# A two-layer attention kernel: GpSimd's bias and split after the last xn_mid tile, and the first row maxima at step 2 in place of step 4

## The edit

At the change of layers the first turn's row maxima run at steps 2 to 7, not 4 to 9, on all engines; the turning of the first group's maxima moves with them from step 8 to step 6, and waits there until the residual of batch 3, which reads the same PSUM bank, is done. GpSimd, in that turn, waits until VectorE has written all four xn_mid tiles of batch 3 before it adds the bias to x of batch 0 and splits the second half of q and k; it used to go on right behind its reciprocal standard deviation.

```diff
-        FIRST_MAXIMA = 4
+        FIRST_MAXIMA = 2
@@ GpSimd, turn
                 if pre is not None:
-                    if not first(pre):
+                    if first(pre):
+
+                        pool.wait_ge(xn_ready[1].sem, xn_ready[1].at(B - 1, NT))
+                    else:
                         split(pre, 0)
                     plus_bias(1, pre)
                     split(pre, 1)
@@ TensorE, turn_max
                 elif g == 1:
                     pe.wait_ge(max_row_ready.sem, max_row_ready.at(b, 1))
+                else:
+                    pe.wait_ge(x_ready[0].sem, x_ready[0].at(B - 1, 2))
                 for n in range(NT):
```

## The computation

```python
# layer 0
xn = ln(x);  q, k, v = xn @ Wq + bq, xn @ Wk + bk + mask, (xn @ Wv + bv) * mask
q = softmax(q.reshape(b, t, h, dh), axis=-1);  k = softmax(k.reshape(b, t, h, dh), axis=1)
y = einsum('bnhd,bhdl->bnhl', q, einsum('bnhd,bnhl->bhdl', k, v)).reshape(b, t, d)
x = x + silu(ln(y) * (1 + scale) + shift) @ W_out + b_out
# layer 1
xn = ln(x);  q, k, v = xn @ q_w + q_b, xn @ k_w + k_b, (xn @ v_w + v_b) * mask
att = softmax(einsum('bnhl,bmhl->bnmh', q, k) + mask_term, axis=2)
y = einsum('bnmh,bmhl->bnhl', att, v).reshape(b, t, d)
x = x + silu(ln(y) * (1 + scale) + shift) @ out_w + out_b
```

## Baseline

| what | before |
|---|---|
| time, median of 3 runs | 430.88 us (430.8 to 432.12) |
| profiled execution: its own time | 432.13 us |
| profiled execution: span | 430.3 us |
| TensorE busy | 393.4 us (91%) |
| VectorE busy | 323.3 us (75%) |
| ScalarE busy | 245.7 us (57%) |
| GpSimd busy | 89.9 us (21%) |
| chain that ended last, by engine | PE 62%, DVE 21%, ACT 6%, issue 6%, POOL 3%, DMA 1% |
| mean granted TensorE clock | 0.988 of full speed |

### One profiled run, no edit

One profiled execution on the slowest core, in us unless ns is written; L12 is line 12 of the kernel. 1 busy time (PEld: TensorE's weight loads), 2 busy tenths in 40 slices (PEclk: granted clock), 3 DMA queues, 4 the chain that ended last, 5 costly groups with the idle time before them and its releaser, 6 DMA issues.

```text
span 430.3 us, 6494 instructions
## 1 busy us (share of the span) xinstructions
PE 393.4 (91%) x1944; PEld 180.1 (42%) x1944; DVE 323.3 (75%) x694; ACT 245.7 (57%) x431; POOL 89.9 (21%) x82
## 2 busy tenths in 40 slices
PE   6988989899958999999989999988999998899996
PEld 2465564744725223334323434523334532233334
DVE  3888979897377896767888877789878786978123
ACT  1242635415522157776667887577797667667742
POOL 2963031230351010252011242101134100100010
PEclk9989999999999999999999999999999999989999
DMA  7930001000464020257220235620036622000101
GB/s 232 373 108 2 24 0 24 2 1 0 157 190 157 15 75 2 75 163 209 75 75 2 76 126 171 196 76 0 0 118 195 187 65 76 1 2 1 51 0 49
DMA packets 25768, 36.08 MB, mean 84 GB/s; under 512 B 2120, under 2 KB 21000, under 8 KB 25744
## 3 DMA queue, kind: packets, MB, share of 16 engines
q1 hardware_dynamic: 25744, 35.79, 26.9%
HBM read 20.96 MB, written 14.69 MB: 83 GB/s over the span
## 4 chain that ended last, share of the span: by engine, by line
PE 62%; DVE 21%; ACT 6%; issue 6%; POOL 3%; DMA 1%; DVEq 0%; ACTq 0%; SPq 0%; POOLq 0%
PE ps L1327 13%; PE ps L1151 11%; PE ps L1311 10%; PE ps L1282 10%; DVE row_max L963 8%; PE ps L1137 4%; PE ps L1122 3%; PE ps L1145 2%; DVE stats L775 2%; PE ps L1197 2%; ACT probs L653 2%; POOL rstd L469 2%; PE ps L1341 2%; DVE xn_in L798 2%; DVE xn_mid L798 1%
## 5 line engine op out<-in xcount | busy, mean ns | idle before, releaser
L963 DVE TENSOR_REDUCE row_max<-ps 128x1 f32<-128x512 f32 x256 | 167.6, 686 | 45.1 <-PE ps L1282 44.4
L653 ACT ACTIVATE probs<-ps 128x512 f32<-128x512 f32 x256 | 142.2, 594 | 63.0 <-PE ps L1311 62.2
L1282 PE MATMUL ps<-k_stack,q_stack 99*128 99x512 bf16 x256 | 98.3, 384 | 7.7 <-DVE row_max L963 5.8
L1311 PE MATMUL ps<-q_stack,k_stack 101*128 101x512 bf16 x256 | 96.5, 383 | 5.0 <-ACT probs L653 5.0
L1327 PE MATMUL ps<-probs,v 128*32 128x512 f32 x512 | 70.9, 611 | 0.0
L1311 PEld LDWEIGHTS ps<-q_stack,k_stack 101*128 101x128 bf16 x256 | 24.6, 98 | 67.0 <-ACT probs L653 34.5
L1282 PEld LDWEIGHTS ps<-k_stack,q_stack 99*128 99x128 bf16 x256 | 25.0, 98 | 55.5 <-DVE row_max L963 38.0
L467 POOL TENSOR_TENSOR var_eps<-mean_var,eps_col 128x4 f32<-128x4 f32 x15 | 3.0, 199 | 175.7 <-DVE mean_var L782 175.7
L1151 PE MATMUL ps<-w_out,tanh_h 128*128 128x256 f32 x128 | 30.6, 380 | 0.2
L481 POOL TENSOR_TENSOR qk_rest<-qk,qk_part 128x1024 f32<-128x1024 f32 x8 | 17.1, 2134 | 57.2 <-ACT qk_part L568 57.2
L1151 PE MATMUL ps<-w_qv,xn_t 128*128 128x512 f32 x64 | 28.8, 592 | 0.0
(11 more groups left out here) (113 smaller groups left out, 502.3 us busy)
## 6 DMA issues: line engine op xcount, KB each, us to landing
scratch<-qk_part SPq DMA_DIRECT2D x16, 384.0 KB, 2.9
q_stack<-scratch SPq DMA_DIRECT2D x16, 384.0 KB
k_stack<-scratch SPq DMA_DIRECT2D x16, 384.0 KB
scratch<-qk_part SPq DMA_DIRECT2D x16, 256.0 KB, 2.5
scratch<-qk_part SPq DMA_DIRECT2D x16, 128.0 KB, 1.8
x<-in_x SPq DMA_DIRECT2D x1, 1536.0 KB, 13.2
out<-x SPq DMA_DIRECT2D x3, 512.0 KB, 3.6
mask_wide<-in_mask_BxSx_fk SPq DMA_DIRECT2D x4, 256.0 KB, 3.1
```

Source lines behind the costliest of these rows:

```text
L653: nc.scalar.activation(probs[:, s % PROBS, hh, :], ps[:, SCORES + u % 3, :], ACT.Exp).then_inc(probs_ready.sem, 1)
L963: nc.vector.tensor_reduce(row_max[:, g, n, m:m + 1], ps[:, MAXIMA + i % 2, :], AX.X, ALU.max).then_inc(a_read.sem, 1)
L1282: mm(ps[:, MAXIMA + i % 2, :], q_stack[0:K_MAX, h, n * P:(n + 1) * P], k_stack[0:K_MAX, h, :], start=True, stop=True).then_inc(a_ps.sem, 1)
L1311: mm(ps[:, SCORES + u % 3, :], k_stack[0:K_EXP, g * HG + hh, m * P:(m + 1) * P], q_stack[0:K_EXP, g * HG + hh, :], start=True, stop=True). ...
```

## A guess before measuring

VectorE's fixed order at the change of layers was taken as the bound; 4.9 us less for eight fewer maxima, less some 0.4 for later transposes, gave a 4.5 us gain: 426.4 us, range 424.3 to 430.0.

## Timing with the edit

The kernel now needs 0.53% less time.

| what | before | after |
|---|---|---|
| median of 16 runs each | 432.11 us (430.8 to 435.05) | 429.86 us (428.8 to 431.5) |
| ratio after / before | | 0.9947, 95% interval 0.993 to 0.9963 |
| profiled execution: its own time | 432.13 us | 429.76 us |
| profiled execution: span | 430.3 us | 428.0 us |
| TensorE busy | 393.4 us | 391.5 us |

The kernel is 0.53% faster: 2.3 us, where 4.5 us was forecast. Medians are over all runs; the ratios leave out runs in a slower state of the chip, of which there is one, 434.67 us, in the third experiment. These are the lines of the changed kernel that answer to the earlier trace rows (timeline: start us, us, engine, line, operation).

The account below looks back on a forecast made before the run.

Parts of the forecast that it names:

- This term: Behind silu and residual at the change of layers: eight row maxima fewer are left, 4.9 us less.
- The step that failed: Transposes of batch 3's xn_mid tiles: end up to 1 us later, TensorE first waiting for the stack; some 0.4 us in the sum.
- strongest way to a slower time: TensorE stands at the stack's load, projections queued, clock falling; slips exceed what eight reads save: 433 us; chance of slower 0.11.
- Its first sentence: Change of layers: VectorE's fixed order sets the end; norm, silu, residual and 24 row maxima precede batch 0's attention.
- The step on GpSimd's wait: Norm of batch 3: GpSimd's wait for the xn_mid tiles takes about 3.6 us out of it.
- with slack: GpSimd's split at the change of layers: ends perhaps 1.3 us later, with slack.

Follow-up runs that it names:

- the third experiment: Against the changed kernel, GpSimd's wait for the xn_mid tiles was removed, leaving only the early row maxima; 429.87 us, ratio 0.9932 to the kernel before.

## Afterwards

### Why the forecast went the right way and had the size wrong

The changed kernel took 429.86 us for 432.11 us, a ratio of 0.9947 (0.993 to 0.9963), within the range; the forecast was 426.4 us, a gain of 4.5 us, twice what came. That the time is 3.5 us over the forecast has two parts: 2.2 us of gain that did not come, and 1.2 us by which the kernel before took longer in sixteen runs than in the three (430.88 us) that the forecast started from.

Times below are counted from the start of VectorE's instruction that writes batch 3's attention output in layer 0 (`y`); "transposes" are TensorE's eight products that turn the four xn_mid tiles, "the stack" is the tile of keys that the first maxima's products read, and "first scores" is the first product of layer 1's attention.

**What gives the gain.** Eight maxima fewer stand between batch 3's silu and the first scores of layer 1. From the end of silu to the first scores it was 16.20 us and is 10.80 us: 5.4 us less, where the forecast had 4.9 us. This term was right. The trace has 0.61 us for each read; the other 0.5 us are three short instructions (147.18 to 147.69 us before) that prepare the first group's maxima for turning and now run while VectorE waits for the output projection.

**The step that failed: "I estimate that they end up to 1 us later than before".** "They" are the transposes, priced at 0.4 us in the sum. They end 15.35 us behind `y`, not 11.28: 4.07 us later. That takes back most of the 5.4 us, and is the main cause of the small gain. The forecast put the stack's landing at 121 us; it landed near 122.1 us. What was missing is the clock: TensorE stood 3.81 us for the stack, and the granted clock fell to half meanwhile, from 121 to nearly 128 us (0.69 on average over 118 to 126 us). The rest of q's projection, the first half of k's and the first three maxima, all queued behind, ran at about half speed. With 16 products of zeros put where TensorE stood, and nothing else changed, the clock stayed at 1.00 and the transposes ended 12.61 us behind `y`, 2.74 us sooner. That kernel took 428.15 us, a ratio of 0.9919 (0.9882 to 0.9956) to the kernel before, a gain of 3.5 us by the ratio; the 1.7 us between its median and the changed kernel's are not clear of noise, the 2.74 us are those of one trace, and with the early maxima alone, where the clock was at half for a shorter time, the transposes ended at 14.42 us.

The other 1.33 us of the 4.07 are left at full clock. The tiles start 3.18 us later than before, behind the stack, four maxima and the q and k projections in TensorE's fixed order; they take 3.9 us less; and from their end to that of the transposes it is 3.43 us, not 1.39, as four more maxima and a v projection stand between. So the early reads cost 5.2 us there, and the shorter norm did not pay for all of it. With the q projection taken out from behind the stack as well, 0.6 us came back in the trace, and nothing that the timings resolve. The forecast had named the main part of this as its strongest way to a slower time (TensorE standing at the stack with the projections behind it and its clock falling) but left it out of the sum, and overstated it there, at 433 us. Its first sentence, that VectorE's fixed order sets the end, does not hold for this piece either: in the changed kernel the chain there is the stack's load (4.25 us) and TensorE's products behind it, up to the tiles at 129.03.

The Trainium skill, "TensorE: Matmul & The Clock Gate", section "HAM oscillation — how this bites in real kernels", describes a kernel whose products start at the lower clock after each wait for a DMA. By that section, the trace agrees: 3.81 us of waiting for the stack, then 0.61 to 0.63 us for products that take 0.38 us. With the early maxima alone the wait was as long and the first product behind it still took 0.39 us; the clock fell some 1.3 us behind its start.

**The step on GpSimd's wait: "takes about 3.6 us out of the norm".** The size was right: the four xn_mid tiles took 5.27 us and take 1.37 us. The cause was wrong. With the maxima early and without the wait the tiles also take 1.37 us, and the kernel takes 429.87 us (ratio 0.9932, 0.9901 to 0.9963): by then GpSimd's bias is over and its split not yet ready. The wait is void beside the early maxima. Made alone, with the maxima where they were, it has the tiles done 1.38 us after they start, right behind the reciprocal standard deviation; the transposes end 4.47 us sooner, the first scores 2.88 us sooner, and the kernel takes 427.01 us (ratio 0.9889, 0.9844 to 0.9935). So the change as made has a part that, made alone, gains about 3 us at equal clock, and a part that makes that gain impossible while it brings another, smaller one. The forecast took them for one gain. Its sum is not hurt by that, which is luck: the 3.6 us came all the same, from the early maxima.

The Trainium skill, "SBUF — State Buffer", section "Who interferes with whom", says that VectorE and GpSimd share one pair of ports, and that of two instructions that both need it the later one waits in full until the other ends. By that rule, the trace agrees in the main: of the four tiles, 0.41 us each where GpSimd was quiet, the first took 2.50 us beside GpSimd's bias (2.34 us) and the second 2.21 us beside its subtraction (2.17 us). Each ended 0.15 us behind GpSimd's instruction, less than the 0.41 us of a whole tile.

**Silu beside the split: not in the forecast.** GpSimd's split was to end 1.3 us later, "with slack"; its last subtraction ended 4.3 us later behind `y`. It ran from 136.99 to 139.11 us, across silu, whose two instructions took 2.35 us for 1.28 us where GpSimd is quiet. From transposes to the end of silu it was 6.19 us, with the clock at half in part of it, and is 6.43 us. In the kernel with the zeros it was 6.42 us, and 5.36 us with the subtraction held back until silu was done, so the overlap costs some 1.1 us up to there. But held back, the subtraction blocked a copy of four columns (1.18 us for 0.15 us) instead, the output projection fell in part to half clock (4.72 us for 3.61 us), and the first scores came 1.63 us later; what the overlap costs in the end stays open.

**The account.** Transposes +4.07, to the end of silu +0.24, to the first scores -5.40: -1.09 us against the first profile of the kernel before, -2.30 us against a second one, in which more of the change of layers was at half clock. Behind the first scores eight traces of seven kernels have 276.9 us to the end, or some 1.5 us more where the clock falls once there; so the stretch's gain is the kernel's gain, and the 2.3 us between the first two profiled executions are 1.1 us of the stretch and 1.5 us of such a fall in the kernel before, less 0.3 us ahead of `y`. Between spans of equal mean clock (0.988: 427.0 to 428.4 us after, mostly 430.0 to 430.8 us before) it is 2.5 us. How much of the 2.3 us between the medians is the stretch, between 1.1 and 2.3 us, two traces of the kernel before can't say. Where else in the span the clock falls differs between executions of one kernel, and why was not tested.

### What to carry to other kernels

Two parts that shorten the same stretch are not added before it is asked whether the one still finds its collision once the other has moved the work. Work put ahead in an engine's fixed order brings its wait along: ask when its input lands, what is queued behind, and whether the engine has anything to do meanwhile; a few products of zeros there were worth 2.7 us of the stretch in the trace. An instruction of GpSimd moved out of one overlap with VectorE is followed to the next one before it is called free. And a part of a change is timed alone: GpSimd's wait by itself took 427.01 us, less than both parts together.

### What was not expected of the hardware

- A VectorE instruction held up beside GpSimd's elementwise work here doesn't run slower in proportion, it lasts until GpSimd's has ended: a copy of 128x4 took 1.18 us and ended at 138.18, GpSimd's subtraction at 138.16. Another copy took 0.89 us and ended at 131.07, the subtraction at 131.05. The tiles ended 0.15 us behind, the first silu instruction some 0.5 us. Row maxima read from PSUM in the same overlaps kept their 0.68 to 0.69 us.
- The same binary has executions whose spans differ by up to 5.3 us (427.7 to 433.0 us) and go with the mean granted clock (the kernel before at 0.992: 428.7 to 429.1 us; at 0.988: mostly 430.0 to 430.8 us; at 0.984: 430.4 to 432.6 us). One fall of the clock behind the first scores costs some 1.5 us, wherever it comes, so one pair of traces can show half, or all, of a difference between medians of 2 us.
